# Four engines' instruction lists put in another order, in a kernel of four graph layers

### Which function is being tuned?

```python
def cheb(inputs, graph, weight, bias):          # K_ORDERS = 4
    eye = jnp.eye(N, dtype=graph.dtype)
    d = jnp.sum(graph, axis=-1) ** (-0.5)
    L = eye[None] - d[:, :, None] * graph * d[:, None, :]
    polys = [eye, L]
    for _ in range(2, K_ORDERS):
        polys.append(2.0 * jnp.matmul(L, polys[-1]) - polys[-2])
    prop = jnp.einsum('kbnm,bmc->kbnc', jnp.stack(polys), inputs)
    return jnp.einsum('kbnc,kcd->bnd', prop, weight[:, 0]) + bias

def _att_layer(h, mask, wv, bv, wk, bk, wq, bq):   # called twice
    v, q, k = jnp.tanh(h @ wv + bv), jnp.tanh(h @ wq + bq), jnp.tanh(h @ wk + bk)
    scores = jnp.einsum('bnd,bmd->bnm', q, k)
    att = jax.nn.softmax(scores * mask - NEG * (1.0 - mask), axis=2)
    return jnp.einsum('bnm,bmd->bnd', att, v)

# _L1_gnn_ref: h1 = tanh(x @ enc_w + enc_b); h2, h3 = two attention layers;
#              relu(relu([h2, h3] @ w1 + b1) @ w2 + b2) @ w3 + b3
# _L2_gnn_ref: relu(norm_adj @ (x @ kernel)), norm_adj from adj + eye
# _L3_gnn_ref: t = adj @ x; where(t > 0.5, t / t, t * 0.0)

h = jnp.maximum(_layernorm(x, axis=-1), 0.0)
x = x + _L0_gnn_ref(h, adj, ...)
h = jnp.maximum(_layernorm(x, axis=-1), 0.0)
x = x + _L1_gnn_ref(h, adj, ...)
h = jnp.maximum(_layernorm(x, axis=-1), 0.0)
x = x + _L2_gnn_ref(h, adj, ...)
h = jnp.maximum(_layernorm(x, axis=-1), 0.0)
x = x + _L3_gnn_ref(h, adj)
```

### What was edited?

The four tables of names are replaced; no step is added, dropped or altered, and each keeps its waits. In the new tables the two graphs stand closer together in the second attention layer, the MLP and the last two layers: on TensorE prop3 of both graphs now follows both MLPs, and prop4 of both follows prop3 of both, where graph 0 had run far ahead. On VectorE all of the second attention layer of both graphs now precedes the first norm of the third layer. The diff of TensorE's and VectorE's second half, and the whole of GpSimd's:

```diff
 ORDER = {
     "tensor": """
...
-        attend_0.1-1 turn2.2-0 turn3.2-0 attend_0.2-0 turn3.1-1 spread_inv.2-0 attend_1.2-0 mlp1_first_0-0
-        mlp1_0-0 spread_inv.1-1 attend_1.1-1 keys_0.2-1 mlp1_first_1-0 keys_1.2-1 mlp1_1-0 mlp2_0-0
-        queries_0.2-1 queries_1.2-1 mlp2_1-0 mlp3_0-0 scores0.2-1 mlp3_1-0 scores1.2-1 values.2-1 scores2.2-1
-        turn0.2-1 scores3.2-1 prop3_first-0 turn1.2-1 prop3-0 turn2.2-1 turn3.2-1 fold3_0-0 fold3_1-0
-        attend_0.2-1 spread_inv.2-1 attend_1.2-1 mlp1_first_0-1 mlp1_0-1 mlp1_first_1-1 mlp1_1-1 mlp2_0-1
-        mlp2_1-1 mlp3_0-1 mlp3_1-1 prop4_first-0 prop4-0 prop3_first-1 prop3-1 fold4_0-0 fold4_1-0 fold3_0-1
-        fold3_1-1 prop4_first-1 prop4-1 fold4_0-1 fold4_1-1""".split(),
...
+        keys_0.2-1 keys_1.2-1 queries_0.2-1 queries_1.2-1 turn0.2-0 scores3.2-0 values.2-0 scores0.2-1
+        scores1.2-1 turn1.2-0 values.2-1 scores2.2-1 turn2.2-0 turn3.2-0 attend_0.2-0 scores3.2-1 turn0.2-1
+        turn1.2-1 spread_inv.2-0 attend_1.2-0 turn2.2-1 mlp1_first_0-0 mlp1_0-0 mlp1_first_1-0 mlp1_1-0
+        turn3.2-1 attend_0.2-1 mlp2_0-0 spread_inv.2-1 attend_1.2-1 mlp2_1-0 mlp3_0-0 mlp1_first_1-1
+        mlp1_first_0-1 mlp1_0-1 mlp1_1-1 mlp3_1-0 mlp2_0-1 mlp2_1-1 mlp3_0-1 mlp3_1-1 prop3_first-0 prop3-0
+        prop3_first-1 fold3_0-0 fold3_1-0 prop3-1 fold3_0-1 fold3_1-1 prop4_first-0 prop4-0 prop4_first-1
+        fold4_0-0 prop4-1 fold4_1-0 fold4_0-1 fold4_1-1""".split(),
...
     "vector": """
...
-        add_mlp_0-0 stats_gcn_0-0 join_gcn_0-0 mask0.2-1 centre_gcn_0-0 bias0.2-1 mask1.2-1 add_mlp_1-0
-        bias1.2-1 norm_gcn_0-0 stats_gcn_1-0 mask2.2-1 join_gcn_1-0 bias2.2-1 centre_gcn_1-0 mask3.2-1
-        norm_gcn_1-0 bias3.2-1 split_probs0.2-1 split_probs1.2-1 scale_y3-0 split_probs2.2-1 add_gcn_0-0
-        split_probs3.2-1 invert.2-1 add_gcn_1-0 stats_last_0-0 join_last_0-0 normalise_0.2-1 stats_last_1-0
-        join_last_1-0 normalise_1.2-1 centre_last_0-0 centre_last_1-0 norm_last_0-0 norm_last_1-0 add_mlp_0-1
-        stats_gcn_0-1 join_gcn_0-1 add_mlp_1-1 centre_gcn_0-1 stats_gcn_1-1 join_gcn_1-1 norm_gcn_0-1
-        centre_gcn_1-1 norm_gcn_1-1 scale_y3-1 add_gcn_0-1 stats_last_0-1 join_last_0-1 add_gcn_1-1
-        centre_last_0-1 stats_last_1-1 last_end_0-0 join_last_1-1 norm_last_0-1 centre_last_1-1 last_end_1-0
-        add_last_0-0 add_last_1-0 norm_last_1-1 last_end_0-1 last_end_1-1 add_last_0-1 add_last_1-1""".split(),
...
+        split_probs1.2-1 split_probs2.2-1 split_probs3.2-1 invert.2-1 normalise_0.2-1 normalise_1.2-1
+        add_mlp_0-0 stats_gcn_0-0 join_gcn_0-0 centre_gcn_0-0 norm_gcn_0-0 add_mlp_1-0 stats_gcn_1-0
+        join_gcn_1-0 centre_gcn_1-0 add_mlp_0-1 stats_gcn_0-1 norm_gcn_1-0 join_gcn_0-1 centre_gcn_0-1
+        add_mlp_1-1 stats_gcn_1-1 norm_gcn_0-1 join_gcn_1-1 centre_gcn_1-1 scale_y3-0 norm_gcn_1-1 add_gcn_0-0
+        add_gcn_1-0 stats_last_0-0 stats_last_1-0 join_last_0-0 join_last_1-0 scale_y3-1 centre_last_0-0
+        centre_last_1-0 add_gcn_0-1 norm_last_0-0 stats_last_0-1 join_last_0-1 norm_last_1-0 centre_last_0-1
+        add_gcn_1-1 stats_last_1-1 norm_last_0-1 join_last_1-1 centre_last_1-1 norm_last_1-1 last_end_0-0
+        add_last_0-0 last_end_1-0 add_last_1-0 last_end_0-1 last_end_1-1 add_last_0-1 add_last_1-1""".split(),
     "gpsimd": """
-        root_cheb_0-0 root_cheb_1-0 roots_0-0 roots_1-0 more_roots-0 root_cheb_0-1 root_cheb_1-1 mask_bias0-1
-        roots_0-1 mask_bias0-0 mask_bias1-1 roots_1-1 add_loops-0 more_roots-1 add_cheb_bias-0 mask_bias1-0
-        scale_loops0-0 mask_bias2-1 add_cheb_bias-1 mask_bias2-0 scale_loops1-0 add_loops-1 scale_loops2-0
-        scale_loops3-0 root_enc_0-0 root_enc_1-0 root_enc_0-1 root_enc_1-1 mask_bias3-0 split_k.1-0 split_q.1-0
-        split_v.1-0 scale_loops0-1 split_k.1-1 scale_loops1-1 split_q.1-1 add_mlp_bias-0 scale_loops2-1
-        split_k.2-0 split_q.2-0 mask_bias3-1 scale_loops3-1 split_v.1-1 split_v.2-0 split_k.2-1 split_q.2-1
-        root_gcn_0-0 scale_own-0 add_mlp_bias-1 root_gcn_1-0 split_v.2-1 root_last_0-0 root_last_1-0
-        scale_own-1 root_gcn_0-1 root_gcn_1-1 root_last_0-1 root_last_1-1""".split(),
+        mask_bias0-0 root_cheb_0-0 root_cheb_1-0 roots_0-0 roots_1-0 more_roots-0 mask_bias0-1 root_cheb_0-1
+        root_cheb_1-1 roots_0-1 roots_1-1 add_loops-0 add_cheb_bias-0 more_roots-1 mask_bias1-0 mask_bias2-0
+        scale_loops0-0 add_cheb_bias-1 add_loops-1 mask_bias1-1 root_enc_0-0 root_enc_1-0 root_enc_0-1
+        root_enc_1-1 split_k.1-0 split_q.1-0 scale_loops0-1 scale_loops1-1 scale_loops2-1 mask_bias3-0
+        scale_loops3-1 split_k.1-1 split_q.1-1 scale_loops1-0 scale_loops2-0 add_mlp_bias-1 split_v.1-0
+        mask_bias2-1 mask_bias3-1 split_v.1-1 split_k.2-0 split_q.2-0 scale_loops3-0 split_k.2-1 add_mlp_bias-0
+        split_q.2-1 split_v.2-0 scale_own-0 split_v.2-1 scale_own-1 root_gcn_0-0 root_gcn_1-0 root_gcn_0-1
+        root_gcn_1-1 root_last_0-0 root_last_1-0 root_last_0-1 root_last_1-1""".split(),
```

More of the change, by code:

```diff
@@ L38 @@
     "tensor": """
[L39 to L48, removed]
@@ L54 @@
-        mlp2_1-1 mlp3_0-1 mlp3_1-1 prop4_first-0 prop4-0 prop3_first-1 prop3-1 fold4_0-0 fold4_1-0 fold3_0-1
-        fold3_1-1 prop4_first-1 prop4-1 fold4_0-1 fold4_1-1""".split(),
+        busy0-0 turn_a0-0 turn_a1-0 ht_cheb_0-0 ht_cheb_1-0 busy1-0 turn_a2-0 turn_a3-0 cheb_weights-0
+        turn_a0-1 prop0_first-0 spread_roots-0 prop0-0 ht_cheb_0-1 turn_a1-1 turn_a2-1 ht_cheb_1-1 fold0_0-0
+        fold0_1-0 turn_a3-1 prop1_first-0 prop1-0 cheb_weights-1 fold1_0-0 fold1_1-0 prop0_first-1 prop0-1
@@ new lines @@
+        spread_roots-1 prop2_first-0 prop2-0 fold0_0-1 fold0_1-1 fold2_0-0 fold2_1-0 prop1_first-1 prop1-1
+        fold1_0-1 ht_enc_0-0 fold1_1-1 ht_enc_1-0 prop2_first-1 prop2-1 encode-0 fold2_0-1 fold2_1-1 keys_0.1-0
+        keys_1.1-0 queries_0.1-0 queries_1.1-0 ht_enc_0-1 ht_enc_1-1 scores0.1-0 encode-1 scores1.1-0
+        queries_0.1-1 queries_1.1-1 keys_0.1-1 keys_1.1-1 scores2.1-0 scores3.1-0 values.1-0 scores0.1-1
+        scores1.1-1 turn0.1-0 values.1-1 turn1.1-0 scores2.1-1 scores3.1-1 turn0.1-1 turn2.1-0 turn3.1-0
@@ new lines @@
+        attend_0.1-0 spread_inv.1-0 turn1.1-1 attend_1.1-0 keys_0.2-0 queries_0.2-0 keys_1.2-0 queries_1.2-0
+        turn2.1-1 turn3.1-1 attend_0.1-1 scores0.2-0 scores1.2-0 spread_inv.1-1 attend_1.1-1 scores2.2-0
+        keys_0.2-1 keys_1.2-1 queries_0.2-1 queries_1.2-1 turn0.2-0 scores3.2-0 values.2-0 scores0.2-1
+        scores1.2-1 turn1.2-0 values.2-1 scores2.2-1 turn2.2-0 turn3.2-0 attend_0.2-0 scores3.2-1 turn0.2-1
+        turn1.2-1 spread_inv.2-0 attend_1.2-0 turn2.2-1 mlp1_first_0-0 mlp1_0-0 mlp1_first_1-0 mlp1_1-0
@@ L56 @@
+        turn3.2-1 attend_0.2-1 mlp2_0-0 spread_inv.2-1 attend_1.2-1 mlp2_1-0 mlp3_0-0 mlp1_first_1-1
+        mlp1_first_0-1 mlp1_0-1 mlp1_1-1 mlp3_1-0 mlp2_0-1 mlp2_1-1 mlp3_0-1 mlp3_1-1 prop3_first-0 prop3-0
+        prop3_first-1 fold3_0-0 fold3_1-0 prop3-1 fold3_0-1 fold3_1-1 prop4_first-0 prop4-0 prop4_first-1
+        fold4_0-0 prop4-1 fold4_1-0 fold4_0-1 fold4_1-1""".split(),
     "scalar": """
-        copy_a0-0 copy_a1-0 copy_a2-0 ht_cheb_0-0 ht_cheb_1-0 copy_a3-0 copy_rows-0 copy_a0-1 copy_a1-1
+        copy_a0-0 ht_cheb_0-0 ht_cheb_1-0 copy_a1-0 copy_a2-0 copy_a3-0 copy_rows-0 copy_a0-1 copy_a1-1
@@ L58 @@
         copy_a2-1 copy_a3-1 ht_cheb_0-1 ht_cheb_1-1 copy_rows-1 ht_enc_0-0 ht_enc_1-0 encode-0 keys.1-0
[L59 to L67, removed]
+        queries_0.1-0 queries_1.1-0 ht_enc_0-1 ht_enc_1-1 round_k.1-0 encode-1 round_q.1-0 lay_bias.1-0
@@ new lines @@
+        exp0.1-0 exp1.1-0 keys.1-1 round_k.1-1 queries_0.1-1 queries_1.1-1 round_q.1-1 lay_bias.1-1 values.1-0
+        exp2.1-0 round_v.1-0 copy_pt0.1-0 exp0.1-1 copy_pt1.1-0 exp3.1-0 exp1.1-1 values.1-1 copy_pt2.1-0
+        copy_pt3.1-0 round_v.1-1 copy_pt0.1-1 exp2.1-1 copy_inv.1-0 exp3.1-1 copy_pt1.1-1 keys.2-0
+        queries_0.2-0 queries_1.2-0 copy_pt2.1-1 round_k.2-0 copy_pt3.1-1 round_q.2-0 copy_inv.1-1 exp0.2-0
+        lay_bias.2-0 exp1.2-0 keys.2-1 queries_0.2-1 round_k.2-1 queries_1.2-1 round_q.2-1 lay_bias.2-1
@@ L68 @@
+        values.2-0 round_v.2-0 copy_pt0.2-0 exp2.2-0 copy_pt1.2-0 exp3.2-0 exp0.2-1 copy_pt2.2-0 copy_pt3.2-0
+        exp1.2-1 values.2-1 round_v.2-1 copy_pt0.2-1 exp2.2-1 copy_inv.2-0 exp3.2-1 copy_pt1.2-1 copy_pt2.2-1
+        hidden1_0-0 copy_pt3.2-1 hidden1_1-0 copy_inv.2-1 hidden2_0-0 hidden2_1-0 hidden1_0-1 hidden1_1-1
         hidden2_0-1 hidden2_1-1 copy_y4-0 copy_y4-1""".split(),
     "vector": """
-        stats_cheb_0-0 stats_cheb_1-0 combine_orders-0 join_cheb_0-0 centre_cheb_0-0 join_cheb_1-0 row_sum0-0
@@ L71 @@
-        row_sum1-0 centre_cheb_1-0 row_sum2-0 norm_cheb_0-0 stats_cheb_1-1 stats_cheb_0-1 row_sum3-0
-        join_cheb_1-1 join_cheb_0-1 norm_cheb_1-0 centre_cheb_0-1 centre_cheb_1-1 row_sum0-1 row_sum1-1
-        cheb_term0_0-0 row_sum2-1 norm_cheb_0-1 cheb_term0_1-0 norm_cheb_1-1 row_sum3-1 scale_y0-0
```

(31 more changed lines are left out.)

### What did one profiled run look like?

The page is one execution under the profiler, slowest core; times in us unless marked ns, Lnnn a source line. Parts: engine busy times, 40 slices in busy tenths (PEclk is TensorE's granted clock), DMA queues, the critical chain, the costliest instruction groups (busy, mean ns, idle before and its releaser), DMA issues.

```text
span 109.5 us, 1894 instructions; the slowest of 8 cores (109.1 to 109.5 us)
## 1 busy us (share of the span) xinstructions
PE 98.4 (90%) x639; PEld 69.4 (63%) x639; DVE 70.0 (64%) x244; ACT 52.8 (48%) x115; POOL 49.6 (45%) x73
## 2 busy tenths in 40 slices
PE   4999999999989799999999999999994999993760
PEld 1356667576744539869769899997652796652420
DVE  0677865231871886889199993723999877937611
ACT  4021636210022589996999996338684624110010
POOL 4025899899940392706689400001956006421300
PEclk9999999999999999999999999999999999999588
DMA  3999920000000000000000000000000000000001
GB/s 80 199 239 333 316 92 6 3 0 0 0 6 0 0 0 0 3 0 3 0 6 0 0 0 0 0 9 0 0 0 0 0 0 6 0 0 0 24 24 48
DMA packets 2457, 3.82 MB, mean 35 GB/s; under 512 B 272, under 2 KB 1296, under 8 KB 2448
## 3 DMA queue, kind: packets, MB, share of 16 engines
q1 hardware_dynamic: 2016, 3.45, 11.3%
q10 hardware_dynamic: 432, 0.26, 0.8%
HBM read 3.44 MB, written 0.26 MB: 34 GB/s over the span
## 4 chain that ended last, share of the span: by engine, by line
PE 68%; DVE 14%; DMA 7%; issue 3%; SPq 3%; POOL 1%; ACT 1%; DVEq 0%
PE banks_g L844 15%; PE banks_g L973 11%; DMA a_nat_g<-adj 7%; PE banks_g L959 6%; PE banks_g L936 4%; PE banks_g L876 3%; PE banks_g L912 3%; PE banks_g L920 3%; PE banks_g L816 3%; PE banks_g L905 2%; DVE stats_g L607 2%; SPq L355 2%; PE banks_g L792 2%; PE banks_g L829 2%; DVE probs_g L703 2%
## 5 line engine op out<-in xcount | busy, mean ns | idle before, releaser
L381 POOL TENSOR_TENSOR rstd_g<-vareps_g,nhalf 128x2 f32<-128x2 f32 x16 | 11.2, 703 | 26.3 <-DVE vareps_g L623 26.3
L692 DVE TENSOR_TENSOR banks_g<-banks_g,a_nat_g 128x512 f32<-128x512 f32 x16 | 11.1, 693 | 3.2 <-PE banks_g L942 3.1
L546 ACT ACTIVATE probs_g<-probs_g,negmax_g 128x512 f32<-128x512 f32 x16 | 11.6, 728 | 2.8 <-DVE negmax_g L703 2.8
L442 POOL TENSOR_TENSOR k_lo_g<-k_t_g,k_hi_g 128x512 fp32r<-128x512 f32 x4 | 5.1, 1277 | 16.3 <-ACT k_hi_g L525 16.2
L711 DVE TENSOR_TENSOR pt_lo_g<-banks_g,pt_hi_g 128x512 fp32r<-128x512 f32 x16 | 10.7, 680 | 1.8 <-ACT pt_hi_g L553 1.7
L844 PE MATMUL banks_g<-at_g,u_g 128*64 128x256 f32 x96 | 11.6, 384 | 0.0
L703 DVE CUSTOM_DVE_ANT_0 probs_g<-banks_g,gate_g 128x512 f32<-128x512 f32 x16 | 10.9, 684 | 0.3
L553 ACT ACTIVATE pt_hi_g<-banks_g 128x512 fp32r<-128x512 f32 x16 | 9.5, 605 | 1.7 <-PE banks_g L959 1.6
L778 PE MATMUL banks_g<-ones_row,ones_bf 128*128 128x512 bf16 x27 | 8.5, 481 | 1.4 <-POOL ones_row L369 1.4
L973 PE MATMUL banks_g<-pt_hi_g,v_hi_g 128*128 128x256 f32 x32 | 9.7, 303 | 0.0
L959 PE MATMUL banks_g<-ident,probs_g 128*128 128x128 f32 x64 | 9.4, 274 | 0.3 <-DVE pt_lo_g L711 0.2
(11 more groups left out here) (106 smaller groups left out, 222.1 us busy)
## 6 DMA issues: line engine op xcount, KB each, us to landing
a_nat_g<-adj SPq DMA_DIRECT2D x8, 256.0 KB, 6.8
square<-w_square SPq DMA_DIRECT2D x1, 800.0 KB, 9.3
x_in_g<-x SPq DMA_DIRECT2D x2, 128.0 KB, 4.8
tall<-w_tall SPq DMA_DIRECT2D x1, 131.5 KB, 8.0
orders<-w_cheb ACTq DMA_DIRECT2D x1, 128.0 KB, 3.1
out<-x_out_g SPq DMA_DIRECT2D x2, 64.0 KB, 1.7
out<-x_out_g ACTq DMA_DIRECT2D x2, 64.0 KB, 1.7
```

The costliest lines, as they stand in the source:

```text
L381: gp.tensor_tensor(g.rstd[:, r], g.vareps[:, r], nhalf[:, 0:ROWS], ALU.pow).then_inc(g.rstd_done, 1)
L546: sc.activation(g.probs[:, i, :], g.probs[:, i, :], ACT.Exp, bias=g.negmax[:, i:i + 1], scale=-1.0, accum_out=g.total[:, i:i + 1]).then_in ...
L692: ve.tensor_tensor(score_bank(g, i), score_bank(g, i), g.a_nat[:, i, :], ALU.mult)\
```

### How long did it take before?

| | |
|---|---|
| median of 3 runs | 112.19 us (112.04 to 112.49) |
| the profiled execution, its own time | 111.32 us |
| its span, first to last instruction, slowest core | 109.5 us (109.1 to 109.5) |
| TensorE matmul busy | 98.4 us, 90% |
| VectorE busy | 70.0 us, 64% |
| ScalarE busy | 52.8 us, 48% |
| GpSimd busy | 49.6 us, 45% |
| share of TensorE in the chain that ended last | 68% |
| share of VectorE in that chain | 14% |

### What was predicted before the run?

It took the kernel as bound by TensorE until shortly before the end, then by VectorE and TensorE taking turns. Terms of -2.3, +2, -1 and +0.2 us gave about -1.1 us, to 111.1 us, range 108.9 to 113.0.

### Did it help?

Faster: a run takes 5.8% less time than it did.

| | before | changed kernel |
|---|---|---|
| median | 112.34 us (4 runs, 112.04 to 112.74) | 105.71 us (4 runs, 105.41 to 105.86) |
| ratio to the kernel before | | 0.9415 (95% interval 0.9378 to 0.9451) |
| span of the profiled execution, slowest core | 109.5 us | 103.6 us |
| spans of its other cores | 109.1 to 109.4 us | 103.0 to 103.5 us |
| mean granted clock, by core | 0.975 to 0.984 | 0.991 to 1.000 |

The kernel became 5.9% faster. The work is the same, and TensorE's busy time still fell by 2.4 us: in the kernel before, a busy TensorE ran at the lower clock for part of the time, which made its matmuls longer. In the session of the first four experiments, nine of the 13 executions of the kernel before were disturbed and are left out, so those intervals are wide, and the four that remain have a median of 111.5 us, where the kernel before took 112.3 us in the other sessions.

The account below looks back on a forecast made before the run.

Parts of the forecast that it names:

- Keeping VectorE's passes apart from GpSimd's streams: VectorE passes beside GpSimd streams: separating them gains nothing, as the probs pass takes 0.69 us with or without a stream.
- The gap at 82 us: TensorE's idle stretch while VectorE serves both graphs: closes, about 1.4 us there, 2.3 us with the smaller gaps around it.
- New waits of 2 us in front of prop3: Behind the MLPs, ahead of prop3: TensorE waits for the norm and the MLP's turns, costing about 2 us.
- a gap of 2.4 us behind it: Between prop3 and prop4 of graph 0: 4.6 us of VectorE work, 2.2 us covered; saves 1 us against the bare norm.
- the 3.4 us that were counted as bare: Graph 1's norm near the end of the kernel before, 98.56 to 101.93 us, taken as standing bare for 3.4 us.
- The net of the end: Last propagations, beside the clock: 2 us of new waits ahead of prop3, against 1 us saved between prop3 and prop4.
- The clock then falls again: At the last propagations: the clock falls for one and perhaps the second, adding 0.2 us for a second slow one in part.
- The strongest way to the other side: At the end: clock low for both prop4 (1.7 us more), MLP waits 1 us longer, giving 113.5 us; slower by over 0.5%: 0.30.

Follow-up runs that it names:

- the first four experiments: Kernel before with ten matmuls under the bare norm (111.51 us), four GpSimd streams cut (110.31), both (109.46); changed kernel with two scale_own streams moved onto h_nat passes (107.23).

### Why was the prediction wrong?

The forecast was 111.1 us (108.9 to 113.0) against a measured 105.71 us, 1.0% faster against 5.9%. The main cause of the outcome is that TensorE no longer stands waiting for VectorE at two places of the second half, which in the kernel before cost time twice: as waits of 1.6 and 2.2 us, and as a clock that fell behind them. Both graphs now stay abreast, so that one graph's norm runs under the other's matmuls, and the waits left there are of 0.5 us. TensorE's idle time between the first scores and the end of the second attention layer fell from 1.9 to 0.1 us, and behind that the kernel gained 2.4 us more for the same work. With the pairing undone in the last two layers alone, the changed kernel had waits of 2.35 and 2.14 us there again and took 113.16 us, 7.4 us more. Keeping VectorE's two-input passes apart from GpSimd's streams is a smaller part, 1.1 to 2.0 us.

- **Keeping VectorE's passes apart from GpSimd's streams "should be worth nothing": wrong, and the step rested on the wrong row.** It was argued from the pass that writes probs (0.69 us with and without a stream beside it), which reads PSUM and one SBUF tensor. The pass that writes h_nat reads two SBUF tensors, and it took 1.35 and 1.12 us beside GpSimd streams of 1.26 and 1.04 us, 0.29 us otherwise. With those streams cut to 2 columns the old order became 1.2% faster (interval 0.1 to 2.2%); with two such collisions put into the new order it went from 105.71 to 107.23 us.
- **The gap at 82 us, where TensorE was busy for 0.56 us of 2, closes, 2.3 us: right mechanism, too small.** For the same work, the stretch from the first scores to the end of the second attention layer became 3.2 us shorter. 1.1 us of it was a collision that stood inside the gap and was not seen; the rest is put down to TensorE's wait for a VectorE that served a trailing graph, which is read from the traces and was not tested by a run of its own.
- **New waits of 2 us in front of prop3, and a gap of 2.4 us behind it: this step failed.** Graph 0's norm was expected to stand bare in both places. The trace after shows two waits of TensorE of about 0.5 us each between prop3 and prop4 and none of over 0.2 us ahead of prop3, since graph 1's MLP steps and the first half of its prop3 were ready to fill in. The gap was also reckoned from too long a norm: of the 3.4 us that were counted as bare, TensorE stood idle in one wait of 2.2 us, and folds and short waits were the rest. The net of the end was forecast as 1 us lost; it gained 1.2 us beside the clock.
- **"The clock then falls again": wrong.** TensorE's waits in the changed kernel are no longer than 0.5 us behind its start, and its last 16 matmuls ran at the full clock (0.991 to 1.000 as the mean of each core). With ten matmuls put under the bare norm of the old order, its last 16 took 2.26 or 2.27 us on all eight cores, where seven of eight had taken 2.81 to 3.58: 1.2 us for one fall on one core (3.50 us against 2.26).
- **A step that was missing: the slowest core of eight pays for falls that others escape.** The forecast read one core, with one fall at the end. In the old order a core could also lose the clock at the 82 us gap (0.50, or 1.2 GHz, from 86 to 88 us on core 0); by the mean clocks some cores lost it at both: in one execution, cores with 0.998, 0.984 and 0.965 took 107.6, 108.7 and 110.7 us. With the fall at the end taken away alone, the old order took 111.51 us, between nothing and 0.8 us gained, as the kernel before is taken from the same session (111.5 us) or from the others (112.3 us); with that and the collisions taken away, 2.0% (0.8 to 3.2%) by the same session and 2.5% by the others. Cores with a mean clock of 0.995 or more had a median span of 107.9 us in the old order and of 103.3 us in the new. So some 4.6 of the 6.6 us between the two medians are there without any fall, and by this estimate the other 2 us are falls that the slowest core no longer has.

The strongest way to the other side, a clock that stays low for both last propagations and longer waits, 113.5 us, did not come, but it is real: it is much like what the kernel with the pairing undone did, at 113.16 us.

What stays open: the collisions and the clock's fall at the end were taken out by themselves and gave 2.0 to 2.5%. That the remaining 3.4 to 3.9% are the spacing of the two graphs is not shown as a sum. Undoing the pairing of the last two layers shows that the new order needs it there, but the kernel so made has two bare norms where the old order had one; for the second attention layer the share is read from the traces and found by subtraction. The first part has a share too: with the old one in front of the new rest the kernel took 107.29 us, 1.6 us more, while the new one in front of the old rest took 112.61 us and gained nothing.

### What carries over to other kernels?

Whether one engine disturbs another is to be read from the instruction form that can be disturbed: list one line's shortest, median and longest pass, and look at what ran beside the longest. A long wait of TensorE (1.6 and 2.2 us here) can cost more than its length, because the clock may fall behind it (1.2 us more here). On eight cores such waits are best closed all together, because in most executions some core falls at whichever is left. Two independent problems on one core are best kept abreast where each alternates between matmuls and a chain of short VectorE passes, so that one's chain lies under the other's matmuls.

### What did the runs show of the hardware that was not expected?

- Not every GpSimd instruction stops a two-input VectorE pass. The root of 2 columns, 0.69 us long, ran beside an h_nat pass that took its usual time; the timeline of the kernel before:

```profile
38.14 0.69 POOL L381 TENSOR_TENSOR rstd_g<-vareps_g,nhalf 128x2 f32<-128x2 f32 x1 [0.25 <-DVE vareps_g L623]
38.17 0.30 DVE L635 SCALAR_TENSOR_TENSOR h_nat_g<-centred_g,rstd_g 128x128 f32<-128x128 f32 x1
```

- A VectorE pass over 2 columns with one SBUF input was stopped too: vareps took 0.51 us beside the stream of k in the kernel before, and 0.70 us beside that of q with k's cut, where 0.16 us is usual; both times it ended 0.02 us behind the stream. The Trainium skill's "SBUF — State Buffer", section "Who interferes with whom", says that `tensor_scalar` can enter a two-port mode, where its operands allow it, and then contends with GpSimd; these two rows agree.
- The same wait does not bring every core's clock down: in one execution of the kernel with the pairing undone, core 4 kept 1.00 behind waits of 2.35 and 2.14 us to the end of its matmuls, and core 5, with the same waits, fell to 0.50. Why the cores differ stays open.
